# A mixture-of-experts tail: 71 expert tiles, and the last two tiles' results joined on TensorE

**Profiler page.** How to read it: one execution, slowest core, us unless ns; L and a number is a source line. 1 busy time by engine, 2 the same in 40 slices (tenths; PEclk the granted TensorE clock), 3 DMA queues, 4 the chain that set the end, 5 groups by cost and what they waited for, 6 DMA issues and landing times.

```text
span 370.1 us, 11470 instructions
## 1 busy us (share of the span) xinstructions
PE 336.3 (91%) x2986; PEld 292.6 (79%) x2986; DVE 310.5 (84%) x1209; ACT 251.9 (68%) x670; POOL 215.3 (58%) x415
## 2 busy tenths in 40 slices
PE   8958999999999999999997899986999999999920
PEld 3526888888878787787876898986999999999920
DVE  6687999999979999999997578989887777778862
ACT  1646788779877888887875576765577777777720
POOL 5000310787786777877776677876555555555640
PEclk9986999999999999999999899999899999999985
DMA  6075720000011000010102122222333222246639
GB/s 160 23 214 148 219 63 2 19 32 25 28 34 35 25 29 22 24 32 32 32 35 58 42 74 83 84 82 81 90 104 86 78 71 72 76 120 201 214 103 275
DMA packets 33243, 29.83 MB, mean 81 GB/s; under 512 B 4749, under 2 KB 27624, under 8 KB 33192
## 3 DMA queue, kind: packets, MB, share of 16 engines
q1 hardware_dynamic: 25832, 17.91, 17.4%
q0 software_dynamic: 4352, 9.45, 7.6%
q10 hardware_dynamic: 3008, 1.89, 1.7%
HBM read 16.50 MB, written 12.73 MB: 79 GB/s over the span
## 4 chain that ended last, share of the span: by engine, by line
PE 81%; DVE 7%; issue 4%; ACT 2%; DMA 2%; POOL 1%; ACTq 0%; DVEq 0%; POOLq 0%
PE ps_oy L1720 9%; PE ps_vc L1720 9%; PE ps_out L1710 9%; PE ps_out L1613 8%; PE ps_oy L1630 7%; PE ps_q L1710 7%; PE ps_vc L1603 4%; PE ps_qT L1595 3%; PE ps_oy L1623 3%; PE ps_qT L1702 2%; PE ps_k L1561 2%; PE ps_k L1710 2%; PE ps_oy L1483 2%; PE ps_vc L1584 2%; PE ps_vc L1585 2%
## 5 line engine op out<-in xcount | busy, mean ns | idle before, releaser
L742 POOL DMA_INDIRECT y_dram<-heads_out,place x72 | 75.4, 1047 | 51.6 <-ACT heads_out L919 40.6
L721 POOL DMA_INDIRECT slots_dram<-rows,row_id x64 | 63.7, 996 | 18.3 <-issue 17.7
L910 ACT ACTIVATE k_prime<-ps_out,b_T 128x128 f32<-128x128 f32 x108 | 32.1, 366 | 20.2 <-PE ps_out L1710 20.1
L910 ACT ACTIVATE k_prime<-ps_q,b_T 128x128 f32<-128x128 f32 x108 | 31.8, 365 | 17.8 <-PE ps_q L1710 17.5
L1720 PE MATMUL ps_oy<-w_tile,k_prime 128*128 128x128 f32 x288 | 38.7, 278 | 4.0 <-issue 3.1
L1720 PEld LDWEIGHTS ps_oy<-w_tile,k_prime 128*128 128x128 f32 x288 | 35.2, 193 | 4.7 <-issue 4.7
L1720 PE MATMUL ps_vc<-w_tile,k_prime 128*128 128x128 f32 x288 | 38.6, 278 | 0.2 <-ACT k_prime L910 0.2
L1408 DVE COPY w_tile<-w_all 128x640 f32 x72 | 37.7, 524 | 1.3
L1710 PE MATMUL ps_out<-sT,w_tile 128*128 128x128 f32 x288 | 38.2, 276 | 0.0
L1613 PE MATMUL ps_out<-context,qT 128*128 128x130 f32 x256 | 37.0, 288 | 0.0
L686 POOL TENSOR_TENSOR rstd<-moments,ln_eps 128x4 f32<-128x4 f32 (+1 forms) x19 | 3.8, 201 | 56.7 <-DVE moments L1031 55.0
(11 more groups left out here) (266 smaller groups left out, 881.5 us busy)
## 6 DMA issues: line engine op xcount, KB each, us to landing
qkv_rows<-slots_dram SPq DMA_DIRECT2D x72, 72.0 KB
y_sum<-y_dram SPq DMA_DIRECT2D x14, 256.0 KB, 3.4
w_all<-in_L_ffn_W SPq DMA_DIRECT2D x1, 2048.0 KB, 13.9
w_all<-in_L_ffn_W SPq DMA_DIRECT2D x8, 256.0 KB, 4.3
out<-h SPq DMA_DIRECT2D x6, 256.0 KB, 6.0
y_dram<-heads_out,place POOLq DMA_INDIRECT x72
slots_dram<-rows,row_id POOLq DMA_INDIRECT x64, 2.3
qkv_rows<-in_L_attn_w_qkv ACTq DMA_DIRECT2D x1, 768.0 KB, 5.8
```

Of the source, the lines that this page charges most:

```text
L721: nc.gpsimd.indirect_dma_start(slots_dram[:, :], bass.IndirectOffsetOnAxis(row_id[:, place_of(p, a), j, k:k + 1], 0), rows[:, place_of(p, ...
L742: nc.gpsimd.indirect_dma_start(y_dram[:, :], bass.IndirectOffsetOnAxis(place[:, a, :], 0), y[:, a, :], None).then_inc(s_placed[a], 16)
L910: last = nc.scalar.activation(hT[:, a % 2, c, :], ps_up[a % 2][0][:, c * P:c * P + P], ACT.Relu, bias=b1_T[:, bass.ds(experts[0] * FC + c, ...
```

**Old kernel.**

| what | value |
|---|---|
| median time | 370.84 us |
| the profiled execution: its own time | 371.88 us |
| the profiled execution: its span | 370.1 us |
| TensorE (PE) busy over the span | 336.3 us, 91% |
| VectorE (DVE) busy over the span | 310.5 us, 84% |
| VectorE busy from 320 to 340 us | 16.44 us of 20 |
| VectorE busy from 340 to 350 us | 8.91 us of 10 |
| TensorE busy from 340 to 350 us | 10.00 us of 10 |
| DMA share from 360 to 370.1 us | 0.92 |
| chain that ended last, by engine | PE 81%, DVE 7% |

**Computes.**

```python
# h: 16 x 256 tokens, 128 features
h = tok_embed(x)                              # position, nesting and segment tables times W
h = h + attention(layernorm(h))               # 8 heads, chunks of 128
z = layernorm(h)
gates = softmax(z @ Wg + bg)                  # 8 experts
vals, idx = top_k(gates, 2)
vals = vals / (sum(vals) + 0.01)
w = sum(one_hot(idx, 8) * vals[..., None], axis=-2)
hid = relu(einsum('nd,edf->enf', z, W1) + b1) # 512 hidden columns
y = einsum('enf,efd->end', hid, W2) + b2
out = h + einsum('ne,end->nd', w, y)
```

**Modification.** The number of expert tiles is bounded by 71 instead of 72. The results of the last two tiles (69 and 70) stay in SBUF and are not placed in `y_dram`. For each of them VectorE compares a table of the token numbers of the last eight token tiles with the token of each row, which gives eight 128x128 matrices of 0 and 1; TensorE multiplies them with the results and accumulates both tiles in two banks of PSUM, and VectorE adds that to `h`. The last read from `y_dram` waits for tiles 0 to 68 only. As not every place of the last eight token tiles is then written, `y_dram` is zeroed there beforehand. The adds of the first chunks come every second tile instead of every third, six of them (three chunks) in the loop, and SyncE writes the first two chunks to the output from within the loop.

```diff
-    FTILES = CHOICES // P + E
+    FTILES = (CHOICES + E * (P - 1)) // P
+    JOINED = 2
+    PLACED = FTILES - JOINED
+        token_at = sb("token_at", [P, TILES - SUMMED, P])
-        SUM_FROM, SUM_EVERY = SUMMED_BY + 5, 3
+        SUM_FROM, SUM_EVERY, SUM_EARLY = SUMMED_BY + 5, 2, 3
+        spread = (q_prime[:, :, :].rearrange("p a c -> p (a c)"),
+                  qT[:, :, :, :].rearrange("p a c t -> p (a c t)"))
+        spread = [t.rearrange("p (n q) -> p n q", q=P) for t in spread]
+        ps_joined = (ps_q, ps_k)
...
+        def zero_last(eng):
+            for k in range(TOP):
+                eng.dma_start(y_at[k][:, SUMMED:TILES, :], y_last[:, 0, :, :]).then_inc(s_y_zero, 16)
         def read_last(eng, k):
-            landed(eng, FTILES)
+            landed(eng, PLACED)
             eng.wait_ge(s_sum, Y_LAST)
...
# SyncE, in load_ahead
+                if isinstance(n, int) and n in (PLACED - 3, PLACED - 1):
+                    write_summed(sp, (n - PLACED + 3) // 2)
...
-            for c in range(Y_LAST):
-                write_summed(sp, c)
             read_last(sp, 0)
...
# GpSimd
+            nc.gpsimd.iota(token_at[:, :, :], [[1, TILES - SUMMED], [TILES, P]], base=SUMMED, channel_multiplier=0,
+                           allow_small_or_imprecise_dtypes=True)
...
+                pool.wait_ge(s_wTc, 3)
+                pool.wait_ge(s_tab_out, 3)
+                step.add(nc.gpsimd.memset(y_last[:, 0, :, :], 0.0))
...
             def place_y(n, a, i, experts):
-                if not live(n, FTILES):
+                if not live(n, PLACED):
                     return
+                if isinstance(n, int) and n == EARLY - 1:
+                    pool.wait_ge(s_y_zero, 16 * TOP)
...
# VectorE, in slot_tile, behind the bias add of tile n - 1
+                if isinstance(n, int) and live(n - PLACED + 2, JOINED):
+                    spread_out(n + 2, experts[2])
                 if isinstance(n, int) and n >= SUM_FROM and (n - SUM_FROM) % SUM_EVERY == 0:
                     add = (n - SUM_FROM) // SUM_EVERY
-                    if add < TOP * Y_LAST:
+                    if add < TOP * SUM_EARLY:
                         add_y(add // TOP, add % TOP)
+            def spread_out(n, expert):
+                i, to = n - PLACED, joined_to[:, n - PLACED:n - PLACED + 1]
+                dve.wait_ge(s_slot[n % RING], 16 * (n // RING + 1))
+                at = slot_rows[:, n % RING, bass.ds(expert + (D + E), 1)]
+                step.done(nc.vector.tensor_scalar(joined_at[:, i:i + 1], at, float(B * S), -float(B * S), ALU.is_ge, ALU.mult))
+                step.done(nc.vector.tensor_tensor(to, joined_at[:, i:i + 1], at, ALU.add))
+                nc.vector.tensor_scalar(spread[i], token_at[:, :, :], to, None, ALU.is_equal).then_inc(s_spread, 1)
...
-            for c in range(Y_LAST, Y_SUMS, 2):
-                for k in range(TOP):
+            for k in range(TOP):
+                for c in range(SUM_EARLY, Y_SUMS):
                     add_y(c, k)
-                    add_y(c + 1, k)
+            for c in range(Y_LAST):
+                at = slice(SUMMED + c * Y_TILES, SUMMED + c * Y_TILES + Y_TILES)
+                dve.wait_ge(s_joined, c + 1)
+                nc.vector.tensor_tensor(h[:, at, :], ps_joined[c][:, :].rearrange("p (t d) -> p t d", t=Y_TILES),
+                                        h[:, at, :], ALU.add).then_inc(s_with, 1)
...
+                dve.wait_ge(s_with, c + 1)
                 nc.vector.tensor_tensor(y_last[:, 0, at, :], y_last[:, 0, at, :],
                                         h[:, SUMMED + c * Y_TILES:SUMMED + c * Y_TILES + Y_TILES, :], ALU.add)\
                     .then_inc(s_tot, 1)
...
# TensorE, behind the last expert tile, for i in range(JOINED)
+            def join(i):
+                n = PLACED + i
+                pe.wait_ge(s_spread, i + 1)
+                pe.wait_ge(s_yr, n + 1)
+                for t in range(TILES - SUMMED):
+                    last = nc.tensor.matmul(ps_joined[t // Y_TILES][:, t % Y_TILES * D:t % Y_TILES * D + D], spread[i][:, t, :],
+                                            y[:, n % RING, :], start=(i == 0 and t % Y_TILES == 0),
+                                            stop=(i == JOINED - 1 and t % Y_TILES == Y_TILES - 1), skip_group_check=True)
+                    if i == JOINED - 1 and t % Y_TILES == Y_TILES - 1:
+                        last.then_inc(s_joined, 1)
```

More of the change, by code:

```diff
@@ L91, in lm_tower_kernel @@
     RING = 6
+    GROUPS = -(-FTILES // RING)
     DIGITS = RING + 2
@@ L98, in lm_tower_kernel @@
     LATER = FTILES - EARLY
+    LISTED = max(EARLY, LATER)
     assert TOP * EARLY_SEQS * S // P - E + 1 >= EARLY
@@ L103, in lm_tower_kernel @@
     assert EARLY < SUMMED_BY <= FTILES - 2 * RING and SUMMED_BY % 2 == 0
+    JOINED = 2
+    PLACED = FTILES - JOINED
+    assert SUMMED_BY + 2 * RING <= PLACED
     def live(n, count=SEQS):
@@ L317, in lm_tower_kernel @@
         no_tiles = sb("no_tiles", [P, 2 * E])
-        past = sb("past", [P, LATER, 2 * E])
-        past_by = sb("past_by", [P, LATER, 2 * E])
+        past = sb("past", [P, LISTED, 2 * E])
+        past_by = sb("past_by", [P, LISTED, 2 * E])
         rows_of = sb("rows_of", [P, 2, E])
@@ L330, in lm_tower_kernel @@
         later_row = sb("later_row", [P, LATER])
-        expert_f = sb("expert_f", [P, LATER])
+        expert_f = sb("expert_f", [P, LISTED])
         second_list = sb("second_list", [P, LATER])
-        first_f = sb("first_f", [P, LATER])
-        tile_expert = sb("tile_expert", [P, FTILES + RING])
+        first_f = sb("first_f", [P, LISTED])
+        tile_expert = sb("tile_expert", [P, GROUPS * RING + RING])
         digit = sb("digit", [P, RING])
-        digits = sb("digits", [P, FTILES // RING, RING])
-        group_f = sb("group_f", [P, FTILES // RING])
-        group_experts = sb("group_experts", [P, FTILES // RING], i32)
+        digits = sb("digits", [P, GROUPS, RING])
+        group_f = sb("group_f", [P, GROUPS])
+        group_experts = sb("group_experts", [P, GROUPS], i32)
         tile_row = sb("tile_row", [P, FTILES], i32)
@@ L357, in lm_tower_kernel @@
         Y_SUMS = SUMMED // Y_TILES
-        SUM_FROM, SUM_EVERY = SUMMED_BY + 5, 3
+        SUM_FROM, SUM_EVERY, SUM_EARLY = SUMMED_BY + 5, 2, 3
         y_sum = sb("y_sum", [P, TOP, SUMMED, D])
         y_last = y_sum[:, :, 0:TILES - SUMMED, :]
+        spread = (q_prime[:, :, :].rearrange("p a c -> p (a c)"),
+                  qT[:, :, :, :].rearrange("p a c t -> p (a c t)"))
+        spread = [t.rearrange("p (n q) -> p n q", q=P) for t in spread]
+        joined_at = sb("joined_at", [P, JOINED])
+        joined_to = sb("joined_to", [P, JOINED])
         rest = y_sum[0:2 * SLOT, :, :, :].rearrange("p k t d -> p (k t d)")[:, 0:6 * HD]
@@ L460, in lm_tower_kernel @@
         s_back = [sem(f"last_y_in{c}") for c in range(Y_LAST)]
+        s_y_zero = sem("last_y_zeroed")
+        s_spread, s_joined = sem("slots_spread"), sem("joined_y_done")
+        s_with = sem("joined_y_added_to_h")
         s_tot = sem("last_totals_ready")
@@ L570, in _ @@
                 .then_inc(s_empty, 16)
+            zero_last(sp)
             sp.wait_ge(s_tiles, 1)
@@ L584, in load_ahead @@
                     sp.dma_start(slot_rows[:, a, :], slots_dram[bass.ds(at, P), :]).then_inc(s_slot[a], 16)
-                elif isinstance(n, int) and n >= 0:
-                    sp.wait_ge(s_meta, min(n + 1, FTILES))
+                elif isinstance(n, int) and 0 <= n < PLACED:
+                    sp.wait_ge(s_meta, n + 1)
                 if isinstance(n, int):
                     read_sum(sp, n)
+                if isinstance(n, int) and n in (PLACED - 3, PLACED - 1):
+                    write_summed(sp, (n - PLACED + 3) // 2)
             early = EarlyTiles(sp, load_ahead)
@@ L1356, in later_words @@
                 dve.wait_ge(s_groups, 1)
-                words_of(EARLY // RING - 1, FTILES // RING)
+                words_of(EARLY // RING - 1, GROUPS)
             def sequence(p, a, half):
@@ L1748, in _ @@
             slot_tiles(pe, slot_tile)
+            for i in range(JOINED):
+                join(i)
 _INS = ['x', 'L0_tok_pos_table', 'L0_tok_nest_table', 'L0_tok_seg_table', 'L0_tok_W', 'L0_attn_w_qkv',
```

**Effect.** Run time went down by 1.3%.

| | before | after |
|---|---|---|
| median time | 370.98 us (369.19 to 371.23) | 365.81 us (364.74 to 367.22) |
| ratio, with its 95% interval | | 0.9873 (0.9824 to 0.9922) |
| span of the profiled execution | 370.1 us | 365.5 us |
| VectorE busy | 310.5 us | 312.3 us |
| TensorE busy | 336.3 us | 338.0 us |

The account below looks back on a forecast made before the run. The prediction took the end to be bound by the last tile's placing, landing, read back, adds and write. 370.84 us less 4.8 for the earlier read plus 1.2 for VectorE's lateness, hedged a little, gave 366.9 us, range 365.0 to 369.0.

Parts of the forecast that it names:

- The gross gain: At the last read back: waiting for tile 68, not the last tile, it could be issued at about 354.4 instead of 359.19, 4.8 us earlier.
- VectorE's lateness: Behind tiles 67 and 68: VectorE 2.5 to 3 us late at tile 68's bias add, perhaps 1.5 us reaching its placing.
- The price of the two comparisons: On VectorE behind tiles 67 and 68: a 128x1024 comparison each, estimated at 1.1 to 1.5 us apiece with the steps around it.
- The quicker pace of the adds: On VectorE near the end: adds of 0.68 us every second tile, counted among the work that makes it late.
- 370.84 - 4.8 + 1.2: Whole kernel: starting time, less the read's earlier issue, plus a charge for VectorE's lateness; given as 366.9 us after hedging.
- hedged a little: Final step of the forecast sum: an unexplained adjustment on the way to 366.9 us.
- its strongest way to be wrong: Kernel end: comparisons at half the assumed rate, VectorE over 5 us late holding TensorE, placing and last totals; about 373 us, slower 0.03.
- The work beside the landing and the read: Kernel end: the joined tiles' 16 small products, two eviction adds of about 0.7 us and six adds of 0.68 us fit there.
- The zeroing and the table lie where nothing waits: Zeroing, table of token numbers and extra GpSimd work: nothing waits for them where they lie, so no time was charged.

**Why the prediction held, and which terms were off.**

The kernel became 5.2 us faster (370.98 to 365.81 us, ratio 0.9873, interval 0.9824 to 0.9922); 366.9 us was forecast. Measured once more on another chip, it became 3.6 us faster (371.69 to 368.11 us, ratio 0.9888).

**The main cause.** The last read of y_dram waits for an earlier tile: number 68, where it was number 71, the last. The placing it waits for is issued at 352.05 us instead of 356.83, and from the read on nothing changed: 10.9 us from ScalarE's issue of the read to the end before, 10.8 after. From TensorE's transpose of tile 66 to the end (the stretch) it took 30.65 us before and 26.5 to 26.9 us after. Both halves of the change were measured alone. With 71 tiles and nothing else the stretch took 28.9 us, and the time went from 371.69 to 369.73 us. With 72 tiles and the last two of them joined on TensorE it took 28.3 us (368.27 against 371.69 us). With 71 tiles and the join taken off it took 28.9 us again. So of 4.1 us, some 1.8 are the missing tile and some 2.0 to 2.4 the join. The medians alone do not show the join on top of the missing tile (367.82 us with it taken off, 368.11 with it, on one chip); at the highest granted clock of each it is 367.06 to 367.82 us against 364.74 to 365.98. (The join is the way of tiles 69 and 70: VectorE makes matrices of 0 and 1 by comparing token numbers, and TensorE sums the two tiles' results through them without y_dram. The placing is GpSimd's indirect write of one tile's 128 rows, its landing the time until they are in y_dram.)

**The gross gain.** The prediction took 4.8 us for the read issued earlier and held that read, adds and last write stay. That is right. Counted from the transpose of tile 66, the sum that was measured is: 4.7 us for the last placing that counts (356.83 to 352.10 in the trace before), less 0.4 us as that placing comes later than it did, less 0.3 us as 2.67 instead of 2.40 us pass from it to the issue of the read, and 0.1 us behind the read: 4.1 us.

**The step that was mis-sized: VectorE's lateness.** The prediction let VectorE be 2.5 to 3 us late at the bias add of tile 68, with 1.5 us of it in the placing of that tile, and took off 1.2 us for it. Measured against the transpose of tile 66, the bias add came 1.5 us late and the placing 0.4 us late. The price of the two comparisons was not what was wrong: with their small steps they held VectorE for 1.03 and 1.13 us, where 1.1 to 1.5 us each were reckoned. The quicker pace of the adds cost nothing there: between the two points VectorE made two adds of 0.68 us before (340.25 and 346.15 us) and two after (341.68 and 346.72 us). Of the 2.2 us of comparisons 0.4 us was made up because with 71 tiles one weight copy fewer (128x512, 0.42 us) stands ahead of that bias add, and the rest of the difference went into gaps that VectorE had had. And ScalarE had not been waiting for that bias add: before, the bias add of tile 68 ended at 349.80 us and ScalarE took its result up only at 350.90, in its own order of work, so 1.1 us of lateness was free. The 0.4 us that is left is 1.5 less 1.1.

The sum as it was written, 370.84 - 4.8 + 1.2, gives 367.2 us; "hedged a little" took off another 0.3 us for no stated reason. With the 0.7 us that was measured in place of the 1.2, the same sum gives some 366.7 us. That the first measurement came out at 365.81 is not the mechanism's doing as far as the traces show: the changed kernel's profile was 0.5 us ahead already at tile 66, and the second measurement, on another chip, gave 3.6 us and not 5.2.

For the comparison the Trainium skill bears on it: VectorE: DVE Perf Modes, "The perf-mode tier table", has `tensor_scalar` in fp32 from SBUF at twice the rate of `tensor_tensor`. The trace agrees: 0.76 us for 1024 columns, against 0.68 us for a `tensor_tensor` of 512.

**What the lateness did besides.** The prediction named as its strongest way to be wrong that VectorE, late, would hold TensorE, the placing and the totals. A little of that happened: TensorE stands idle for 0.41 and 0.45 us ahead of the down products of its last two tiles. It cost nothing, since the adds of the joined sums come behind seven other adds of VectorE (353.16 to 357.4 us), which end after TensorE's last join product (356.5 us).

**The work beside the landing and the read.** Right, but with little to spare: VectorE ended its joined adds 0.61 us before the read had landed in one profile of the changed kernel, 1.50 us in the other. With three joined tiles the chain goes through TensorE's join products and the joined adds instead, and the same stretch is 26.5 us, no shorter; the read was issued no earlier there either.

**The zeroing and the table lie where nothing waits.** Nothing contradicts it. Without the zeroing, tile 66 was transposed at 340.85 us, against 340.44 in the changed kernel at the same granted clock. With 71 tiles alone, without the zeroing and the table, it was at 337.50 us, against 336.98 to 337.25 us in three variants that have both. The stretch without the zeroing was 28.65 us, 1.8 to 2.2 us longer; that came from the landing of tile 68's results and its read (4.65 us from placing to read instead of 2.67 and 3.14), far from the zeroing.

**What the prediction did not name.** The landing of the placing is not a constant 2.2 us. The chain showed 2.23 and 2.70 us in two profiles of the changed kernel, 4.20 us with the zeroing taken out, and 3.78 us with one comparison moved a tile ahead, where a placing 0.4 us earlier brought nothing. With the chunks read back earlier it was 2.24 us, with a stretch of 26.0 us and 365.83 us of time (ratio 0.9862). That version and the one with three joined tiles (ratio 0.9842) are not told apart from the change by their intervals. And the output writes share the end with the read: without 1 MB of them the slowest part of the read landed in 4.7 us, against 5.0 to 5.5 in every other profile, the stretch was 25.4 us, and the kernel took 364.24 us (ratio 0.9833, not clear of the change by its interval). The Trainium skill, DMA: Bandwidth & Descriptors, "Issuing engines are not separate DMA queues", says that DMAs of all engines run on the same 16 DMA engines and interleave. The trace agrees as far as it goes: what SyncE writes slows what ScalarE and SyncE read.

**What to carry to other kernels.**

When everything behind a loop waits for the last iteration's round trip through memory, ask whether the last iterations can keep their results on chip and be added from there: two tiles taken off the round trip gave 2.0 to 2.4 us, for 3.7 us of TensorE work (352.75 to 356.5 us) that hid beside it. Before charging added work on a loaded engine to the end, look at what the next engine in line was waiting for; its own order of work may hide 1 us. And look where the chain goes after each step: a third tile kept back gained nothing clear of noise, as the chain had moved from the read to the join.

**What the runs showed of the hardware that was not expected.**

- GpSimd computing at the very end is dear. With two adds on it (1.26 and 1.59 us) that ended near 361.9 us, DMA traffic ended before 365 us and the span only at 369.4 us; the median of ten executions was 371.16 us, against 365.81 and 368.11 for the changed kernel. The changed kernel, whose GpSimd's last row starts at 352.05, ended 3.5 us after the issue of its last write; here it took 7.0 us. What happens in the gap no row shows, and that GpSimd's work is what makes it is a reading from this one edit.
- A VectorE add of 128x512 from SBUF took 1.63 us instead of 0.69 us when it ran against GpSimd's. The Trainium skill, SBUF — State Buffer, "SBUF: two separate sides", calls the port pair that the two share an exclusive lock and not a bandwidth split, and says that a VectorE instruction with two SBUF inputs contends for it with a GpSimd one that reads SBUF, the one that starts first holding it to its end. The trace agrees: the VectorE add starts 0.5 us behind GpSimd's second one (360.26) and ends only 0.5 us after that has ended, while VectorE's add before it, which started first (360.03), took its usual 0.70 us.
- The landing of one and the same placing (128 rows of 512 bytes) took from 2.2 to 4.2 us in the chains of the runs here, while the DMA engines were mostly idle in part of that time (busy 0.15 to 0.26 from 351 to 353 us in the profile with 3.78 us). Reads of 512 KB issued up to 4.2 us ahead go with the long ones, though not with every one of theirs (2.23 us in the changed kernel's first profile); the cause stays open.
